# The head's product with the head as weights, in four column strips, and a turn of its result on VectorE

### Which function is being tuned?

```python
Bx = einsum('bni,bri->bnr', x, B[ids])            # rank 16
c = einsum('bnr,bor->bno', Bx, A[ids])            # ALPHA / RANK = 1
result = einsum('bnd,od->bno', c, W_base) + b_base
logits = einsum('bnd,ed->bne', c, W_gate)         # 8 experts
probs = softmax(logits)
top_p, top_i = top_k(probs, 2)
top_p = top_p / sum(top_p)
route_w = sum(one_hot(top_i, 8) * top_p[..., None], axis=-2)
h = einsum('bnd,erd->bner', c, A_ffn)             # 8 experts x rank 16
delta = einsum('bner,eor->bno', h * route_w[..., None], B_ffn)
return x + result + delta
```

### Which lines change?

The head of a batch becomes the stationary operand and the tokens the moving one. Strip j takes the tokens whose number within each 128 lies in the j-th group of 32, for all four sub-tiles. Its 24 result rows lie on partitions 32j to 32j+23 of `tok_ps`, and the token runs along the columns. VectorE turns the 128 x 128 block in squares of 32 into `hold_sb` in SBUF, and the routing and the making of `z` read that instead of PSUM. TensorE's wait for the reuse of `tok_ps` is on the turn instead of on the making of `z`. The buffer `ahead` becomes the same as `apart`.

```diff
+        hold_sb = sb("hold_sb", [P, SUB, QUAD])
-        ahead = sb("ahead", [P, SUB, EXPERTS, EXPERTS])
+        ahead = apart
-        hold_ps = tok_ps[:, 0:SUB * HOLD].rearrange("p (s h) -> p s h", s=SUB)
+        strips_ps = tok_ps[:, 0:P]
+        hold_ready = sem("hold_ready")
...
                 dve.wait_ge(hold_done, b + 1)
-                logits = hold_ps[:, :, RANK:HOLD]
+
+                dve.transpose(hold_sb[:, :, :].rearrange("p t h -> p (t h)"), strips_ps).then_inc(hold_ready, 1)
+                dve.wait_ge(hold_ready, b + 1)
+                logits = hold_sb[:, :, RANK:HOLD]
...
                 for t in range(SUB):
                     dve.tensor_tensor(z_sb[:, t, :, :],
-                                      hold_ps[:, t, 0:RANK].unsqueeze(1).to_broadcast([P, EXPERTS, RANK]),
+                                      hold_sb[:, t, 0:RANK].unsqueeze(1).to_broadcast([P, EXPERTS, RANK]),
...
             def multiply_head(b):
+
                 pe.wait_ge(bx_ready, b + 1)
                 if b > 0:
-                    pe.wait_ge(z_ready, SUB * b)
-                for t in range(SUB):
-                    mm = pe.matmul(hold_ps[:, t, :], bx_sb[:, t * P:(t + 1) * P], head_sb[:, place(b), :], start=True, stop=True)
+                    pe.wait_ge(hold_ready, b)
+                tokens = bx_sb[:, :].rearrange("p (t j i) -> p j t i", t=SUB, j=STRIPS)
+                for j in range(STRIPS):
+                    mm = pe.matmul(strips_ps[QUAD * j:QUAD * j + HOLD, :], head_sb[:, place(b), :], tokens[:, j, :, :], start=True, stop=True)
                 mm.then_inc(hold_done, 1)
...
-            pe.wait_ge(z_ready, 3 * SUB)
+            pe.wait_ge(hold_ready, 3)
```

### Where does the old version spend its time?

The page is one execution under the profiler, slowest core; times in us unless marked ns, Lnnn a source line. Parts: engine busy times, 40 slices in busy tenths (PEclk is TensorE's granted clock), DMA queues, the critical chain, the costliest instruction groups (busy, mean ns, idle before and its releaser), DMA issues.

```text
span 239.2 us, 2957 instructions
## 1 busy us (share of the span) xinstructions
PE 232.4 (97%) x1135; PEld 100.3 (42%) x1135; DVE 126.9 (53%) x260; ACT 35.2 (15%) x68; POOL 23.3 (10%) x50
## 2 busy tenths in 40 slices
PE   7899999999999999999999999999999999999993
PEld 3334743434442443444343533343344254354441
DVE  0101320200755464394783980985298389579983
ACT  2110003131300400102300104300430000010000
POOL 2101010000002000100020030012001101101000
PEclk9999999999999999999999999999999999999999
DMA  5999999999999999999999999999979986824996
GB/s 198 309 409 418 413 417 421 422 418 419 418 419 423 423 420 422 423 423 425 355 387 427 426 419 427 385 390 322 340 301 374 333 349 264 349 93 197 394 373 263
DMA packets 16576, 88.57 MB, mean 370 GB/s; under 512 B 2290, under 2 KB 5490, under 8 KB 6578
## 3 DMA queue, kind: packets, MB, share of 16 engines
q1 hardware_dynamic: 10514, 58.00, 61.1%
q0 software_dynamic: 4160, 29.62, 29.9%
q10 hardware_dynamic: 1888, 0.75, 1.2%
HBM read 54.82 MB, written 33.55 MB: 369 GB/s over the span
## 4 chain that ended last, share of the span: by engine, by line
PE 91%; DMA 5%; SPq 1%; DVE 0%; issue 0%; DVEq 0%
PE out_ps L710 31%; PE g_ps L650 21%; PE g_ps L710 16%; PE bx_ps L679 12%; DMA m_sb<-WT 5%; PE out_ps L665 3%; PE tok_ps L687 3%; PE out_ps L660 2%; PE tok_ps L725 2%; PE bx_ps L693 1%; SPq L238 1%; PE g_ps L665 0%; DVE x_sb L598 0%; PE g_ps L660 0%; PE tok_ps L733 0%
## 5 line engine op out<-in xcount | busy, mean ns | idle before, releaser
L710 PE MATMUL out_ps<-zt_sb,m_sb 128*128 128x512 f32 x168 | 77.7, 597 | 0.0
L598 DVE SCALAR_TENSOR_TENSOR x_sb<-out_ps,bias_sb,x_sb 128x512 f32<-128x512 f32 x74 | 53.5, 748 | 15.3 <-PE out_ps L710 11.2
L650 PE MATMUL g_ps<-m_sb,a_sb 128*128 128x512 f32 x128 | 57.4, 597 | 1.1 <-DVE a_sb L246 0.9
L710 PEld LDWEIGHTS out_ps<-zt_sb,m_sb 128*128 128x128 f32 x168 | 31.0, 190 | 39.1 <-issue 35.5
L710 PE MATMUL g_ps<-zt_sb,m_sb 128*128 128x512 f32 x86 | 41.9, 599 | 0.0
L650 PEld LDWEIGHTS g_ps<-m_sb,a_sb 128*128 128x128 f32 x128 | 23.5, 190 | 30.0 <-issue 28.2
L598 DVE SCALAR_TENSOR_TENSOR x_sb<-g_ps,bias_sb,x_sb 128x512 f32<-128x512 f32 x37 | 27.2, 748 | 14.0 <-PE g_ps L710 12.2
L679 PE MATMUL bx_ps<-x_sb,b_sb 128*32 128x512 f32 x224 | 26.0, 595 | 0.0
L710 PEld LDWEIGHTS g_ps<-zt_sb,m_sb 128*128 128x128 f32 x86 | 15.7, 190 | 19.3 <-issue 17.6
L386 POOL DMA_DIRECT2D out<-x_sb x24 | 12.8, 534 | 99.7 <-DVE x_sb L598 99.7
L436 ACT ACTIVATE m_sb<-out_ps 128x512 f32<-128x512 f32 x28 | 14.5, 602 | 25.6 <-PE out_ps L665 25.6
(11 more groups left out here) (79 smaller groups left out, 102.4 us busy)
## 6 DMA issues: line engine op xcount, KB each, us to landing
x_sb<-xT SPq DMA_DIRECT2D x28, 1024.0 KB, 14.9
out<-x_sb POOLq DMA_DIRECT2D x24, 1024.0 KB, 9.4
m_sb<-WT SPq DMA_DIRECT2D x16, 1024.0 KB, 12.1
out<-x_sb SPq DMA_DIRECT2D x7, 512.0 KB, 3.0
m_sb<-xT SPq DMA_DIRECT2D x3, 1024.0 KB, 17.6
out<-m_sb POOLq DMA_DIRECT2D x3, 1024.0 KB, 9.4
m_sb<-EgT SPq DMA_DIRECT2D x1, 1088.0 KB, 11.1
be_sb<-BeT SPq DMA_DIRECT2D x1, 1024.0 KB, 13.0
```

Of the source, the lines that this page charges most:

```text
L598: dve.scalar_tensor_tensor(out=x, in0=out_bank[OUT_BANK[n]][:, :], scalar=bias_sb[:, c:c + 1], in1=x, op0=ALU.add, op1=ALU.add).then_inc(o ...
L650: mm = pe.matmul(g_ps[q % 2][:, :], a_sb[:, c, :, :].rearrange("p b r -> p (b r)"), w_ring[:, s, i, :], start=(c == 0), stop=(c == CH - 1))
L710: pe.matmul(out_bank[OUT_BANK[n]][:, :], m_sb[:, b // STRIPS, c // QC, b % STRIPS, (c % QC) * P:(c % QC + 1) * P], zt_sb[:, b % Z_SLOTS, : ...
```

### What were the times without the change?

| what | value |
|---|---|
| median of 3 runs | 241.41 us |
| profiled execution, its own time | 240.89 us |
| span of the profiled execution | 239.2 us |
| granted clock of TensorE, mean | 1.0 |
| TensorE (PE) busy | 232.4 us, 97% of the span |
| weight loads (PEld) | 100.3 us, 42% |
| VectorE (DVE) | 126.9 us, 53% |
| ScalarE (ACT) | 35.2 us, 15% |
| DMA | 88.57 MB, mean 370 GB/s |
| chain that ended last | PE 91%, DMA 5%, the head's line (L687) about 3% |

### Did it help?

The kernel needs nearly the same time, 0.48% less.

| | before | after |
|---|---|---|
| median of 20 runs, us | 241.78 (241.04 to 244.08) | 241.00 (239.37 to 242.21) |
| after / before | | 0.9952, 95% interval 0.9930 to 0.9974 |
| span of the profiled execution, us | 239.2 | 238.4 |
| its own time, us | 240.89 | 240.04 |

A forecast was written before the change was run, and what follows sets the result against it. TensorE was taken to bound the kernel, 97% busy with 91% of the last chain. Terms 0.1 + 0.65 - 0.3 + 1.2 = 1.65 us off 241.4 gave 239.75; predicted 239.7 us, range 238.4 to 241.0.

The forecast's parts named there:

- batch 1: Second head, on TensorE: the whole saving of 0.65 us stays.
- The head: 0.35 us by strips, a saving of 0.45 us (0.65 in the second): Head's product on TensorE: 0.35 us instead of 0.81 to 1.00, saving about 0.45 us a head, 0.65 in the second.
- batches 3, 6 and 7: Batches with six banks in rotation: each keeps about 0.4 us of the head's saving, 1.2 us in the sum.
- The turn: 0.33 us on the routing's path: VectorE's added turn of 128x128 f32 out of PSUM: about 0.33 us with its semaphore, ahead of the routing.
- The rival price of about 1 us for a turn in squares: VectorE's turn costs about 1 us, waits of batches 0, 2, 3, 6, 7 grow 0.7 each: 243 us; slower 0.08.
- Batch 2 loses 0.3 us: VectorE's eviction sets the routing's start, so the shorter head gains nothing and TensorE's wait grows by the turn, 0.3 us.
- Batches 4 and 5 hide the head behind ScalarE's copies: nothing.: ScalarE's copies of m gate the next products, so the shorter head in these batches brings nothing.
- Batch 0 keeps 0.1 us.: VectorE turns z as soon as it has it, so 0.45 - 0.33, 0.1 us, of the saving stays.
- DMA has slack.: Transfers: the late loads land microseconds ahead of use, so they do not hold the kernel; no time counted.
- The rival by which the queues, busy most of the span, bound the whole kernel: From the experiments: queues busy 99 to 100% limit the time; without the turn, ratio 0.995; no chance given.

### Why was the prediction right in direction and size, and where its terms missed?

The prediction said 1.65 us faster (239.7 us, range 238.4 to 241.0). Measured were 241.00 us at the median against 241.78 before in the same series, a ratio of 0.9952 (0.9930 to 0.9974), 1.2 us. The time lies on the upper bound of the range, with nothing to spare, and that it did not fall outside is partly luck. Of the 1.25 us between 239.75 and 241.00, 0.37 us is the base (241.41 in the prediction, 241.78 in the series), and the rest is gain that was priced too high.

The main cause of the gain is the shorter head on TensorE. It is small because something else set TensorE's time in three of the eight batches, because the turn took part of it back, and because the entry into the strips costs time of its own. In numbers, a batch's stage being the time from the start of its product with B to the start of the next one in the profiles:

- The eight heads took 7.0 us of TensorE's chain before (0.80 to 1.00 us each) and about 2.8 us after (0.35 to 0.36 us each where the chain shows them), 4.2 us less.
- Some 1.8 us of this was saved where TensorE had to wait for something else: in batches 4 and 5 for ScalarE's copies of m (0.65 us each), in batch 0 for a load of W (0.46 us).
- VectorE's turn takes 0.31 us, and 0.33 us with its wait. With the new head kept and only the turn taken out, the kernel came to a ratio of 0.9926 to the kernel before (0.9900 to 0.9953), and two stages differed from the changed kernel through the turn: batch 2 by 0.36 us and batch 4 by 0.18 us. So the turn cost about 0.5 us. Batch 0 differed by 0.45 us as well, but there the load of W had landed 0.46 us earlier in the stage, and at most 0.15 us can be the turn's.
- The entry into the strips took about 0.1 us in each of batches 2, 3, 6 and 7, an eviction ahead of batch 2's routing 0.2 us, and batch 1 fell 0.1 us short. What is left of the 4.2 us is about 1.1 us, the sum of the stages.

Step by step:

- **The head: 0.35 us by strips, a saving of 0.45 us (0.65 in the second).** The duration was right, 0.35 to 0.36 us. Where nothing else held TensorE (batches 3, 6 and 7) 0.34 to 0.35 us arrived, and 0.52 in batch 1. In batches 3, 6 and 7 the missing 0.1 us goes with the change of tile shape. The start of the output ahead of the head and the head itself lay 0.96 us apart in batch 2 before (98.47 to 99.43) and 1.06 us after (98.24 to 99.30): the first weight load came 0.05 us after the end of ScalarE's copy of Bx before, and 0.31 us after. In batch 1, where 32x32 tiles stand ahead of the head in both kernels, the head began no later (5.40 and 5.41 us after the start of the stage). There the 1.00 us of the chain was too high a price: from the head to the next product of W it was 0.92 us before (79.63 to 80.55) and 0.36 after (79.94 to 80.30). The prediction put the whole change of shape inside the 0.35 us. The Trainium skill, TensorEngine Tiling (Array Packing), "Key Properties", says that changing the tiling mode drains TensorE. The 0.1 us, and its absence in batch 1, are in accord with that.
- **The turn: 0.33 us on the routing's path.** Right: 308 ns of mean duration, 0.33 us with the wait. The rival price of about 1 us for a turn in squares falls with this. The Trainium skill, VectorE: DVE Perf Modes, "The three transpose paths", states 311 ns for VectorE's turn of 128x128 in bf16. The trace shows nearly the same, 308 ns, for f32 from PSUM.
- **Batch 2 loses 0.3 us, since VectorE's eviction, not the head, sets when the routing starts.** Right in the main: it lost 0.21 us. TensorE waited 0.53 us there, and 0.16 us even with the turn taken out. The head did count a little, though: without the turn the routing began 0.15 us earlier in the stage than before, and the stage gained 0.15 us. The 0.36 us of the turn comes on top. With the turn done three times this stage lost 0.69 us more, the whole of two turns.
- **Batches 4 and 5 hide the head behind ScalarE's copies: nothing.** That the head is hidden was right: with three quarters of it left out of these two batches, the time stayed (ratio 0.9989, 0.9962 to 1.0016). "Nothing" was wrong for batch 4, which lost 0.19 us. The turn delays VectorE's evictions in the stage of batch 3 by 0.21 us and with them a store that a copy of m must wait for; it landed at 147.09, and TensorE resumed at 147.83, 1.09 us after the head began instead of 0.91. With the turn out this loss was gone; with three turns it grew to 0.49 us. The prediction followed the turn to the next wait on TensorE, and not through a store to ScalarE.
- **Batch 0 keeps 0.1 us.** It lost 0.05. As predicted, z was ready a little earlier in the stage than before (its making ended 11.66 instead of 11.72 us after the start). But z did not set when TensorE went on. In the kernel before and in the kernel after, the next product of W waited for a load of W: it landed at 63.63 before and 63.93 after, and the product began at 63.76 and 64.06. Where that load was early (the kernel before with only the turn added, where it landed at 63.42), the product began 0.21 us after the last z. By that distance it could have begun at 63.76 in the changed kernel, 0.3 us earlier than it did. In the run without the turn this stage gained 0.40 us, but there the load landed 0.41 us earlier in the stage than before, and without that the stage could not have gained. Why it landed earlier stays open; it had been issued some 12 us ahead of the first head.
- **DMA has slack.** No load of x holds TensorE in the chain after. But a load of W set batch 0, before and after the change, and a store set batch 4: the two losses that the prediction missed both run through a transfer.

The terms that were mis-sized, against the sum of 1.65 us: batch 0 by 0.15, batch 1 by 0.13, batch 2 by 0.09 the other way, batches 3, 6 and 7 together by 0.16, batch 4 by 0.19. That makes 0.54, and 1.65 - 0.54 = 1.11 us is what the stages show.

The rival by which the queues, busy most of the span, bound the whole kernel falls: under the same transfers, two more turns on VectorE made the stages 3.03 us longer, and taking the turn out shortened those of batches 2 and 4 by 0.54 us. In batch 0 a transfer does set the time. What stays open is the size of the turn's cost with the old head. Added alone it made the kernel 1.0045 times as long (1.0019 to 1.0071), 1.1 us, while the stages of its profile show 0.50.

### What carries over to other kernels?

When work is moved off the busiest engine to one that is half idle, price it at each place where the busiest engine waits for that one: here 0.3 us on VectorE cost 0.36 us in one batch, 0.18 us in another, at most 0.15 us in a third and nothing in the other five. Follow a delay on the slower side through evictions, stores and buffer reuse as well, not only to the next direct wait. Ask of each saved stretch what gate follows it: two of the eight heads stood in the shadow of ScalarE's copies and one in that of a load, and shortening them brought nothing. And before a difference between two profiles is put down to the edit, look at when the transfers landed: one load, issued some 12 us ahead of the first edited instruction, came 0.4 us earlier in one run, and that looked like a gain of the edit.

### What did the runs show of the hardware that was not expected?

In these traces the first weight load of a strip did not run ahead behind a matmul of the full array. In batch 0 before the change, the head's first 128x128 weights were loaded at 58.33, 0.43 us ahead of their matmul at 58.76:

```profile
58.33 0.19 PEld L687 LDWEIGHTS tok_ps<-head_sb,bx_sb 128*128 128x128 f32 x1 [0.24 <-issue]
58.76 0.97 PE L687 MATMUL tok_ps<-head_sb,bx_sb 128*128 128x24 f32 x8
```

The narrow head's first load and matmul both stand at 59.10, with the load engine idle for 0.76 us before:

```profile
59.10 0.14 PEld L694 LDWEIGHTS tok_ps<-bx_sb,head_sb 128*24 128x24 f32 x8 [0.76 <-issue]
59.10 0.42 PE L694 MATMUL tok_ps<-bx_sb,head_sb 128*24 128x128 f32 x8
```

In batch 2 the copy of Bx ended at 99.20 before and at 98.98 after, and the first weight load of the head came 0.05 us and 0.31 us later (the first row is the kernel before):

```profile
99.25 1.04 PEld L687 LDWEIGHTS tok_ps<-head_sb,bx_sb 128*128 128x128 f32 x8 [0.49 <-ACT bx_sb L442]
...
99.29 0.14 PEld L694 LDWEIGHTS tok_ps<-bx_sb,head_sb 128*24 128x24 f32 x8 [0.76 <-ACT bx_sb L444]
```

Behind a product of the full array the entry into the strips so cost about 0.1 us (0.09 to 0.10 us in batches 0, 2, 3, 6 and 7), in addition to the head's own 0.35 us; behind products in 32x32 tiles, in batch 1, it cost 0.01 us. Within the strips the overlap held: eight instructions of 128 columns passed in 0.36 us.
